# Scoring the four global rows between the last projections, and moving late weight splits behind the kept h

### What is the reference?

```python
h = _layernorm(x) * (1 + ca) + sa
q, k, v = h @ Wq.T, h @ Wk.T, h @ Wv.T          # rotary embedding on q, k; 32 heads of 64
out_local = sliding_window_attention_blockwise(ql, kl, vl, 256)
out_global = softmax(causal(qg @ kg.T / 8)) @ vg   # 2 heads, all 2048 tokens as keys
x = x + ga * (concat(out_local, out_global) @ Wo.T + bo)
h = _layernorm(x) * (1 + cb) + sb
hidden = silu(h @ w_gate) * (h @ w_up)
x = x + gb * (keep_2_of_4(hidden) @ w_down)
```

### What does the change do?

- The four global rows' scores are made before the loop. Both heads of a query tile are scored together, into two banks, and these eight steps (units "S") stand between the last projections and G units.
- The exponentials are named one by one and spread over the 16 turns of the loop. A turn now transposes two key tiles for both query tiles, head by head, in one of four banks, and the product with the values has `vg` as the weights and the two query tiles (256 columns) moving; before, one query tile's weights were loaded and 128 columns of `vg` moved.
- The division by the sums is made once, on the turned output; the unit AG moves out of the last pair to turn 14.
- K1 and Q1 are split before the loop, and V1 in the first pair; the three were split in the loop.
- EPS is added as the bias of the square root and no longer by an instruction of DVE. Some POOL splits wait for the group's statistics.
- In the FFN two of the weights' low parts on DVE (those of `g2` and `u2`) move from steps 1 and 2 to behind the low parts of the kept h.

```diff
-          ("T", 3, 0), ("T", 3, 1), ("K", 0, 2), ("KT", 2), ("T", 3, 2), ("T", 3, 3), ("V", 0, 0), ("G", 3, 0), ("G", 3, 1), ("V", 0, 1), ("KT", 3)]
+          ("T", 3, 0), ("T", 3, 1), ("K", 0, 2), ("KT", 2), ("T", 3, 2), ("T", 3, 3)]
+G_LEAD = [("V", 0, 0), ("S", 0, 3), ("G", 3, 0), ("S", 0, 0), ("G", 3, 1), ("S", 0, 1), ("S", 1, 3), ("KT", 3),
+          ("S", 1, 0), ("V", 0, 1), ("S", 0, 2), ("S", 1, 1), ("S", 1, 2), ("V", 0, 2)]
+G_TURNS = 16
+G_EXP_AFTER = {0: (0, 1, 2), 1: (1, 0, 0), 2: (0, 1, 3), 3: (1, 0, 1), 4: (1, 0, 2), 5: (1, 0, 3), 6: (1, 1, 0), 7: (1, 1, 1), 9: (1, 1, 2), 11: (1, 1, 3)}
+G_SIDE = {9: [("TK", 0)], 11: [("TQ", 0)], 14: [("AG",)]}
...
-PAIR_SPLITS, _queue = {}, []
+PAIR_SPLITS, _queue = {}, [("V1", _h, ("V", 0, 2)) for _h in range(2)]
-GLOBAL_SPLITS = {4 * (_i // 2 + 1) + _i % 2: [(_u, _i % 2)] for _i, _u in enumerate(_u for _u in ("K1", "Q1", "V1") for _ in range(2))}
-SPLIT_BEFORE = {("T", 2, 3): ["V0"]}
+SPLIT_BEFORE = {("T", 2, 3): ["V0"], ("T", 3, 3): ["K1"], ("G", 3, 1): ["Q1"]}
...
                 w.low(pool, "G")
+                pool.wait_ge(rstd_done, 2 * 2)
                 w.low(pool, "Q0")
                 for u in BEFORE:
+                    if u == ("T", 2, 3):
+                        pool.wait_ge(rstd_done, 2 * 4)
                     side(u)
                     if u == ("T", 1, 3):
+                        pool.wait_ge(rstd_done, 2 * 3)
                         w.low(pool, "K0")
...
-                    nc.scalar.activation(std[:, :], mv[:, :, 1], ACT.Sqrt).then_inc(std_done, 1)
+                    nc.scalar.activation(std[:, :], mv[:, :, 1], ACT.Sqrt, bias=eps[:, 0:1]).then_inc(std_done, 1)
...
+                for u in G_LEAD:                      # ScalarE
+                    if u == ("V", 0, 2):
+                        g_exponent(0, 1, 0)
+                        g_exponent(0, 1, 1)
+                    if u[0] != "S":
                         side(u)
+                    if u == ("S", 0, 2):
+                        for ch in range(4):
+                            g_exponent(0, 0, ch)
+                for n in range(G_TURNS):
+                    g_weights_high(n)
+                    if n in G_EXP_AFTER:
+                        g_exponent(*G_EXP_AFTER[n])
+                    for u in G_SIDE.get(n, []):
+                        side(u)
...
+                def g_scores_step(qt, ch):            # TensorE
+                    i, width = G_STEPS.index(("S", qt, ch)), g_width(qt, ch)
+                    pe.wait_ge(side_read, NUMBER["KT", GROUP_SLOTS.index(4 * ch)] + 1)
+                    if i >= 2:
+                        pe.wait_ge(g_max, 2 * (i - 1))
+                    for m, (a, b) in enumerate(((qg_hi, kg_hi), (qg_hi, kg_lo), (qg_lo, kg_hi))):
+                        for hd in range(2):
+                            rows = slice(D * hd, D * hd + D)
+                            last = nc.tensor.matmul(g_score_bank(i, hd)[:, 0:width], a[rows, qt * P:(qt + 1) * P],
+                                                    b[rows, ch * 4 * P:ch * 4 * P + width], start=(m == 0), stop=(m == 2))
...
+                def g_values(n):
+                    hd, blocks = n // 8, g_blocks(n)
+                    pe.wait_ge(g_pt_lo, n + 1)
+                    for t in sorted({t for t, _ in blocks}):
+                        queries = [qt for s, qt in blocks if s == t]
+                        p0, out = blocks.index((t, queries[0])) * P, hd * OWN * P
+                        for m, pt in enumerate((ptg_hi, ptg_lo)):
+                            last = nc.tensor.matmul(ps_o[:, out + queries[0] * P:out + OWN * P], vg[:, t, hd, :],
+                                                    pt[:, n % PT_RING, p0:p0 + len(queries) * P],
+                                                    start=(t == 0 and m == 0), stop=(t == SLOTS - 1 and m == 1))
...
                             if n == 1:                # FFN, VectorE
                                 kept_low(0, (1,))
+                                split(1)
                             select(selections(n)[-1])
+                            if n == 1:
+                                split(2)
                     elif kind == "d" and n == CHUNKS - 1:
                         kept_low(n, (1,))
-                    split(step)
+                    if step not in (1, 2):
+                        split(step)
```

More of the change, by code:

```diff
@@ L202, in outputs_of @@
     return [g for g in SPLIT_OUTPUT if g.stop == pair + 1]
-SIDE = (BEFORE + [u for s in range(-1, G_STEPS) for u in GLOBAL_SIDE.get(s, [])]
+SIDE = (BEFORE + [u for u in G_LEAD if u[0] != "S"] + [u for n in range(G_TURNS) for u in G_SIDE.get(n, [])]
         + [u for j in range(PAIRS) for u in first_units(j) + second_units(j)] + AFTER)
@@ L207 @@
 ROPED = [u for u in SIDE if u[0] in ("Q", "K", "G", "GQ")]
-HIGHED = [u for u in SIDE if u[0] in ("T", "G", "V", "KT", "QT", "AG", "TK", "TQ")]
+HIGHED = [u for u in SIDE if u[0] in ("T", "G", "V", "KT", "QT", "TK", "TQ")]
 TURNED = [u for u in SIDE if u[0] == "T"]
@@ L295, in stage_attention @@
         eps = sb("eps", [P, 1], F32, hold)
-        g_den = sb("g_den", [P, 2, 4], F32, hold)
-        ag_tok = sb("ag_tok", [P, OWN, P], F32, hold)
+        g_least = sb("g_least", [P, OWN, 2, 4], F32, hold)
+        g_neg = sb("g_neg", [P, OWN, 2], F32, hold)
+        g_den = sb("g_den", [P, OWN, 2, 4], F32, hold)
+        g_total = sb("g_total", [P, G_ROWS], F32, hold)
+        g_inverse = sb("g_inverse", [P, G_ROWS], F32, hold)
+        ag = sb("ag", [P, OWN * P], F32, hold)
         turn = sb("rope_parts", [P, ROPE_RING, 2, OCT], F32, hold)
@@ L318, in stage_attention @@
             with ExitStack() as rows:
-                prob_g = sb("prob_g", [P, 2, TOK], F32, rows)
+                prob_00, prob_01, prob_11 = [sb(f"prob_g{r}", [P, TOK], F32, rows) for r in ("00", "01", "11")]
                 ptg_hi = sb("ptg_hi", [P, PT_RING, GT * P], F32R, rows)
                 ptg_lo = sb("ptg_lo", [P, PT_RING, GT * P], F32R, rows)
+                prob_10 = sb("prob_g10", [P, TOK], F32, rows)
+                prob_g = ((prob_00, prob_01), (prob_10, prob_11))
         x1 = sb("x1", [P, OWN, HID], F32, hold)
@@ L380, in hT, with g_width, g_score_bank, g_turn_bank @@
             return (hT0_hi, hT0_lo) if k == 0 else (hTg_hi, hTg_lo)
[L382 to L390, removed]
+        g_rows = h_full[:, 0, 0:OWN * P]
+        def g_width(qt, ch):
+            return 3 * P if (qt == 0 and ch == 3) else 4 * P
+        def g_score_bank(i, hd):
+            return (ps_p if i % 2 else ps_s)[hd]
+        def g_turn_bank(n):
+            return (ps_s + ps_p)[n % 4]
+        def g_blocks(n):
+            m = n % 8
+            return [(t, qt) for t in (2 * m, 2 * m + 1) for qt in range(OWN) if (t, qt) != (SLOTS - 1, 0)]
         def block_cols(qt):
@@ L610, in _, with g_exponent, g_weights_high @@
                         normalize(NORM_AFTER[u])
[L612 to L621, removed]
+                def g_exponent(hd, qt, ch):
+                    act.wait_ge(g_min, qt + 1)
+                    part = prob_g[hd][qt][:, 4 * P * ch:4 * P * ch + g_width(qt, ch)]
+                    nc.scalar.activation(part, part, ACT.Exp, bias=g_neg[:, qt, hd:hd + 1], scale=-1.0,
+                                         accum_out=g_den[:, qt, hd, ch:ch + 1]).then_inc(g_exp, 1)
+                def g_weights_high(n):
+                    width = len(g_blocks(n)) * P
                     act.wait_ge(g_pt, n + 1)
@@ L624, in g_weights_high @@
                         act.wait_ge(g_pv, n - PT_RING + 1)
[L625 to L637, removed]
-                        side(u)
+                    nc.scalar.activation(ptg_hi[:, n % PT_RING, 0:width], g_turn_bank(n)[:, 0:width], ACT.Copy).then_inc(g_pt_hi, 1)
+                for u in G_LEAD:
+                    if u == ("V", 0, 2):
+                        g_exponent(0, 1, 0)
+                        g_exponent(0, 1, 1)
+                    if u[0] != "S":
+                        side(u)
+                    if u == ("S", 0, 2):
[7 more added lines that the diff above has]
+                        side(u)
+                act.wait_ge(g_pv, G_TURNS)
+                nc.scalar.activation(both[:, :, :], ps_o[:, :].rearrange("p (h n) -> p h n", h=2), ACT.Copy).then_inc(g_copied, 1)
                 def weights_high(j, k):
@@ L731, in _ @@
                 exponents(LAST, 1, 1)
-                side(("AG",))
+                act.wait_ge(side_read, NUMBER[("AG",)] + 1)
+                act.wait_ge(side_done, NUMBER["O", OCTETS - 3, OWN - 1] + 1)
+                nc.scalar.activation(chunks(slice(PAIRS, PAIRS + 1))[1][:, 0, :], ag[:, :], ACT.Copy).then_inc(ag_high, 1)
                 outputs_high(outputs_of(LAST - 2)[0])
@@ L816, in side @@
                     elif kind == "AG":
+                        pe.wait_ge(g_inv, 3)
                         for t in range(OWN):
```

(113 more changed lines are left out.)

77 lines of the change are left out of this document (21 added, 56 removed), and 2 rows, old and new, of the table PAIR_UNITS.

### What does the profiler show before the change?

How to read it: one execution, slowest core, us unless ns; L and a number is a source line. 1 busy time by engine, 2 the same in 40 slices (tenths; PEclk the granted TensorE clock), 3 DMA queues, 4 the chain that set the end, 5 groups by cost and what they waited for, 6 DMA issues and landing times. The chain is left out here.

```text
span 383.6 us, 5978 instructions; the slowest of 8 cores (378.3 to 383.6 us)
## 1 busy us (share of the span) xinstructions
PE 335.2 (87%) x1943; PEld 276.6 (72%) x1943; DVE 290.9 (76%) x758; ACT 231.6 (60%) x469; POOL 131.3 (34%) x84
## 2 busy tenths in 40 slices
PE   0338887979989999999999999999989789699995
PEld 0328675858768887888888888888868568488884
DVE  2696585844477669888897889988987788988874
ACT  3464555554287854788677767889778346544410
POOL 0045252631104442574428362855667000000000
PEclk9999898989999999999999999999999999899999
DMA  8999071020000249063202731432331029830001
GB/s 184 290 319 312 12 267 63 15 95 2 1 2 14 97 107 331 3 197 106 85 1 28 274 110 51 149 132 110 112 111 69 41 88 304 310 135 42 0 3 55
DMA packets 12127, 44.36 MB, mean 116 GB/s; under 512 B 1088, under 2 KB 4160, under 8 KB 8640
## 3 DMA queue, kind: packets, MB, share of 16 engines
q1 hardware_dynamic: 10944, 39.78, 31.5%
q10 hardware_dynamic: 1152, 4.19, 3.6%
HBM read 43.45 MB, written 0.52 MB: 115 GB/s over the span
## 5 line engine op out<-in xcount | busy, mean ns | idle before, releaser
L135 POOL TENSOR_TENSOR w_lo<-w_raw,w_hi 128x1024 fp32r<-128x1024 f32 (+1 forms) x36 | 81.8, 2291 | 66.8 <-ACT w_hi L123 66.8
L765 PE MATMUL side<-w_hi,hT_hi 128*128 128x512 f32 (+3 forms) x152 | 42.8, 407 | 8.3 <-DVE hT_lo L1119 6.6
L686 ACT ACTIVATE prob<-prob,negmax 128x256 f32<-128x256 f32 (+1 forms) x60 | 33.4, 561 | 15.6 <-DVE negmax L1216 15.6
L123 ACT ACTIVATE w_hi<-w_raw 128x1024 fp32r<-128x1024 f32 (+1 forms) x40 | 38.8, 1010 | 3.2 <-DMA w_raw<-wq 3.2
L765 PE MATMUL side<-w_lo,hT_hi 128*128 128x512 f32 (+3 forms) x152 | 39.3, 383 | 0.0
L765 PE MATMUL side<-w_hi,hT_lo 128*128 128x512 f32 (+3 forms) x152 | 37.7, 371 | 0.0
L1216 DVE CUSTOM_DVE_ANT_0 prob<-ps_s,mask_sb 128x256 f32<-128x256 f32 (+1 forms) x60 | 26.9, 486 | 12.3 <-PE ps_s L907 12.3
L765 PEld LDWEIGHTS side<-w_hi,hT_hi 128*128 128x128 f32 x152 | 26.6, 204 | 13.0 <-DVE hT_lo L1119 7.0
L783 PE MATMUL side<-ident,xg 128*128 128x128 f32 x64 | 12.8, 325 | 24.8 <-ACT xg L539 13.9
L765 PEld LDWEIGHTS side<-w_lo,hT_hi 128*128 128x128 f32 x152 | 29.2, 204 | 4.9
L645 ACT ACTIVATE pt_hi<-ps_p 128x512 fp32r<-128x512 f32 (+2 forms) x44 | 21.4, 523 | 18.0 <-PE ps_p L927 18.0
(11 more groups left out here) (228 smaller groups left out, 887.4 us busy)
## 6 DMA issues: line engine op xcount, KB each, us to landing
xg<-x_groups SPq DMA_DIRECT2D x16, 256.0 KB, 6.6
w_raw<-wo SPq DMA_DIRECT2D x4, 1024.0 KB, 4.9
w_raw<-wq SPq DMA_DIRECT2D x3, 1024.0 KB, 10.6
w_raw<-wk SPq DMA_DIRECT2D x3, 1024.0 KB, 9.5
w_raw<-wv SPq DMA_DIRECT2D x3, 1024.0 KB, 5.6
w_late_raw<-wd SPq DMA_DIRECT2D x3, 1024.0 KB, 6.7
w_mod<-wmod SPq DMA_DIRECT2D x4, 512.0 KB, 11.0
rope_sb<-wmod ACTq DMA_DIRECT2D x4, 512.0 KB, 6.2
```

The costliest lines, as they stand in the source:

```text
L123: self.nc.scalar.activation(self.parts(u)[0][:, part, 0:n], raw[:, part, 0:n], ACT.Copy).then_inc(self.hi_done, 1)
L135: self.nc.gpsimd.tensor_tensor(self.parts(u)[1][:, part, 0:n], self.raw_place(u)[0][:, part, 0:n], f32(self.parts(u)[0][:, part, 0:n]), AL ...
L686: nc.scalar.activation(row, row, ACT.Exp, bias=negmax[:, c:c + 1], scale=-1.0, accum_out=den[:, c:c + 1]).then_inc(exped, 1)
L765: last = nc.tensor.matmul(out, left[a][:, c, left_cols], right[b][:, c, right_cols], start=(k == 0), stop=(k == 3 * n_chunks - 1))
```

### What were the times without the change?

| what | before |
|---|---|
| time, median of 3 runs | 386.63 us (385.85 to 386.96) |
| the profiled execution's own time | 385.36 us |
| its span on the slowest core (cores: 378.3 to 383.6) | 383.6 us |
| busy in the span: PE / DVE / ACT / POOL | 335.2 / 290.9 / 231.6 / 131.3 us |
| busy in 85 to 100 us: PE / DVE / ACT / POOL | 14.43 / 6.43 / 5.24 / 2.76 us |
| busy in 107.6 to 139.5 us, the loop over the global rows: PE / DVE / ACT / POOL | 30.19 / 21.34 / 25.03 / 14.26 us |
| busy in 145 to 240 us, most of the pairs: PE | 93.74 us |
| the 16 high parts of the global rows' turned weights, L625 ACT | 9.3 us |
| the 6 halves of weights split beside the global rows, L123 ACT | 6.3 us |
| FFN, the four matmuls of `ps_d` from 333.51 and those from 335.21 | 1.90 and 1.88 us |
| FFN, the next four, from 336.91 | 1.10 us |

### What was expected?

TensorE was taken to bound the kernel where the change acts. From 386.6 us, 10 for the global rows and 3.5 for the FFN gave 373, with unseen waits 374; range 369.5 to 379.5 us.

### Did it help?

Run time went down by 3.0%.

| what | before | after |
|---|---|---|
| time, median | 386.79 us (4 runs, 385.85 to 387.14) | 373.77 us (4 runs, 372.81 to 375.93) |
| ratio, 95% interval | | 0.970 (0.967 to 0.974) |
| span of the profiled execution, slowest core | 383.6 us | 371.7 us |
| busy PE / DVE / ACT / POOL in it | 335.2 / 290.9 / 231.6 / 131.3 us | 324.0 / 281.9 / 231.6 / 132.0 us |

The kernel is faster by 3.0% (2.6 to 3.3%). Where that came from is best read from fixed points of TensorE's timeline on all eight cores of the profiled execution. Each row is the median over the cores; the stretches over the global rows agree within 0.1 us between cores, those before and behind scatter.

What follows compares the result with a forecast made beforehand.

Steps and rivals of the forecast that it cites:

- Step 1: Loop over the global rows: TensorE busy 30.19 of 31.9 us, so what it saves before the pairs reaches the end.
- Step 2: Global rows: TensorE loses 12.5 us of work, values from about 14.5 to 7.5 us, scores from 11 to 5.5.
- Step 3: Before the loop: waits of 1 us for the rope sum, 1 to 2 us for minima and first exponentials.
- Step 4: EPS bias and AG give 0.5 us, GpSimd's (POOL) waits may take as much: nothing net.
- Step 5: FFN: the 2.08 us wait for kept h's low part and 1.6 us of slow matmuls go, about 3.5 us.
- Moving AG out: Unit AG leaves the last pair: with the bias a gain of 0.5 us, which the POOL waits may take.
- the unseen: Whole kernel: something lost to waits not foreseen, taking the sum from 373 to 374 us.

### Why the forecast of 374 us came true, and where its steps were off

The time was forecast at 374 us and measured at 373.77. Part of that is luck: two terms were too large, one was missing, and they cancelled.

**Main cause: the global rows, 8.0 of the 12 to 13 us.** From the last transposition of x to the first local scores the kernel takes 43.8 us instead of 51.8. Two things had to come together. TensorE had to do less: the two heads' scores run side by side (a pair of 512-column products in 0.23 us), and a value product moves 256 columns in about the time that 128 took. And ScalarE had to be cleared: with its six halves of weight splits (6.3 us) put back into the loop and all else kept, the stretch took 50.0 us, 6.2 more. Of these, 2.15 us are a hold of another kind: GpSimd's subtractions went back with the splits, and one of them kept a copy on VectorE for 2.48 us instead of 0.29, with TensorE waiting behind it. That leaves about 4 us for ScalarE and, of the 8.0 gained, about 4 for less TensorE work alone; both are estimates, and no run moved the splits while keeping the old scores and value products. With every score product made twice the stretch grew by 2.9 us, with the value products halved in width by 2.9. Those three, 2.9 + 2.9 + 4, exceed 8.0, as they would where TensorE and ScalarE are near balance and each hides part of the other's excess.

**Step 1, TensorE bounds this stage and what it saves arrives at the end: right before, half right after.** It was busy for 30 of 32 us in the old loop. In the new one ScalarE's high part and exponential, 1.18 us together, set the first turns. That too was forecast (17 to 18 us of ScalarE against 15 of TensorE; the loop takes 19.05 from its first transposition to the first local scores).

**Step 2, 12.5 us less TensorE work: mis-sized, 9.7 measured (busy time of one core).** By the distances from one start to the next, the scores gave 5.7 us (12.4 to 6.7; 5.5 forecast) and the values 5.6 (about 15.3 to 9.7; 7 forecast). The spacing of 0.12 us for wide value products holds inside a group of four. But each turn has only four, and in the loop's first turns the first holds up the second for 0.22 to 0.23 us, so a turn's values take some 0.6 us instead of 0.48. The price was read inside a row of equal matmuls and applied to short ones. The rest of the gap is in part no work: the 62 transpositions went from 6.4 to 7.25 us, as some of TensorE's waiting for ScalarE in the first turns is recorded with them.

**Step 3, 2 to 3 us lost to waits: right, 2.3 us.** The wait for the rope sum was 1.10 us, that for a minimum 1.20; as old waits went, TensorE's idle time rose by 1.8 us in all. Net of both steps: 10 forecast, 8.0 measured.

**Step 4, the bias and GpSimd's waits give nothing net: wrong, they gave 3.6 us.** This is the step that failed. The last unit of the group stage came at 81.95 us instead of 85.55. In the kernel before, an add on four numbers per partition on VectorE took 2.24 to 2.27 us instead of 0.17 in two groups of every core, and ended with GpSimd's subtraction. With GpSimd's waits taken out again the hold moved to the next small instruction (1.70 us instead of 0.16) and the stage ended at 83.45; with the waits kept and the add put back it ended at 82.05. I had looked for what the new waits might delay, not for what the old overlap cost. The trace showed it: a small group's mean time, far above what its four elements can need.

**Step 5, the FFN gives 3.5 us: mis-sized, 1.4 to 1.6 measured.** The 2.08 us wait for the low part of the kept h went. A new one of 0.53 us, for the low part that had been moved back, came. And the 1.6 us of slow matmuls behind the wait were counted as always there: they stood in the trace of the slowest core, but only three of eight cores had them (51.0 us in that stretch, the others 49.4). On the slowest core two groups of four matmuls took 1.90 and 1.88 us instead of 1.10, at a granted clock of 0.51. With the old order put back, the wait came back on seven of eight cores and slow matmuls behind it on one.

**Not in the sum: some 1.5 us given back later.** The local heads' pairs take 144.1 us instead of 143.4; TensorE waits 1.3 instead of 0.7 us for VectorE in the first pair. There VectorE begins its first minimum 2.06 us after the first local scores instead of 0.70 (core 0), as the last steps on the global rows' output, which wait 1.40 us for a copy on ScalarE, stand right before it; no run changed that order. Behind the last scores the stage takes 19.9 instead of 19.15 us: TensorE waits 1.67 instead of 1.30 us for a low part, where the two transpositions of the unit AG stood before; that it is their going that costs the time is argued, not tested. Moving AG out was counted as a gain and gave none. The 0.75 us more between the first gate matmul and the first with wd is within the cores' scatter (26.0 to 28.8); the seven other variants of the new kernel have medians of 26.2 to 27.6.

Sum of the steps: forecast -10 - 3.5 and 1 us for the unseen = -12.5; measured on the median core -3.6 - 8.0 + 0.7 + 0.75 + 0.75 - 1.4 = -10.8 by medians, -12.4 by the cores' ends.

### What carries over to other kernels?

When two engines are near balance, price each against the other: less work on the busy one was worth about 4 us, by estimate, until 6.3 us of work had also left the engine next in line, and then the two were worth 8.0. An edit that puts work back on one engine can put it back on another too: 2.15 of the 6.2 us that the splits cost in the loop came by way of GpSimd. In a trace, look for small instructions with large times, and what their end coincides with, before looking for idle time; no wait shows there, for the engine counts as busy. A cost read from the slowest core may be a hazard of that core: look at the other seven before adding it to a sum.

### What did the runs show of the hardware that was not expected?

- An instruction of VectorE on 128x4 elements took up to 2.39 us, 14 times its 0.17, while GpSimd subtracted 128x1024 tiles, and ended with GpSimd's instruction. It hit an add with a constant and a product of two SBUF tensors, and with splits in the loop a copy of 128x256 (2.48 us instead of 0.29). The reciprocal (0.18 us) and the statistics instructions beside them were not held.
- Score products on rows 0 to 63 and 64 to 127 ran side by side even when three of the one half were issued ahead of three of the other: 24.8 us before the loop either way, and the starts are recorded in pairs. The Trainium skill, page "TensorE: Matmul & The Clock Gate", section "Part 3: Packing small matmuls — row/col tiling", has small matmuls on different rows of the array overlap, which the trace agrees with by 0.23 us for a pair. It also says that matmuls start strictly in program order; the recorded starts here don't agree with that across the two halves.
- A float32r matmul of 256 columns costs 0.12 us inside a row of such, one of 128 columns 0.11, and one of 512 columns 0.23, each with its weight load. So the narrow one wastes nearly half of what it costs.
